# Sandwich layer (attention, then a tensor-train ffn): two weight loads moved within GpSimd's order, and the static orders planned again

## What was changed

bo and wo are now issued in front of `rotp` (0, 0) instead of (1, 1). In `plan`, an ffn job that has not begun is held back once all `av` are placed and while a wo job is still to come; `full` is 1, so that TensorE may leave the half-height mode to run a full-height job; and `ktd`, `qtd` and `xtd` are taken to last 6500 ns before 60,000 ns. All orders come from the plan made with these values.

```diff
-    kn = dict(look=300, early=4, full=0, q=0.0, w=4.2, f=6.2)
+    kn = dict(look=300, early=4, full=1, q=0.0, w=4.2, f=6.2)
...
             if n >= NTILES * n_half:
                 continue
+            if what == "ffn" and a_next == n_avs and pos["wo"] < NTILES * 2:
+                continue
             g, nb = divmod(n, n_half)
...
         for what, n_half in (("qkv", 3), ("wo", 2), ("ffn", 2)):
+            if what == "ffn" and a_next == n_avs and pos["wo"] < NTILES * 2:
+                continue
             g, nb = divmod(pos[what], n_half)
...
                 if name in ("load", "xr") and t < 62000:
                     dur = 9500
+                elif name in ("ktd", "qtd", "xtd") and t < 60000:
+                    dur = 6500
                 order[e].append((name,) + idx)
...
-                if ev == ("rotp", 1, 1):
+                if ev == ("rotp", 0, 0):
                     p.dma_start(out=bob[:], in_=bass.AP(bo_t, 0, [[0, 128], [1, 1024]])).then_inc(s_bo, 16)
                     for c in (0, 4):
                         p.dma_start(out=bass.AP(wo, c * 1024, [[8 * 1024, 128], [1024, 4], [1, 1024]]),
```

## The program it belongs to

```python
# attention: 16 query heads, 4 key/value heads of 64, causal, rotary on q and k
x = x + _layernorm(_L0_attn_ref(_layernorm(x), Wq, bq, Wk, bk, Wv, bv, Wo, bo))
#   ... out = softmax(q @ k.T / 8, causal) @ v ; return out @ Wo + bo
# ffn: complex product with W_real, W_imag (512 x 512), each unfolded from G1, G2
x = x + _layernorm(_L0_ffn_ref(_layernorm(x), G1_R, G2_R, G1_I, G2_I, bias_real, bias_imag))
```

## Baseline

| what | value |
|---|---|
| time before, median of 3 runs (lowest to highest) | 866.48 us (866.27 to 867.99) |
| the profiled execution: its own time, and its span | 866.08 us, 864.5 us |
| spans of the 8 cores | 850.1 to 864.5 us |
| busy share of TensorE / ScalarE / VectorE / GpSimd | 89% / 72% / 68% / 59% |
| bo and the two wo loads issued on core 1 | 58.83 to 61.00 us |
| `xf` loads, issue to landing, first 90 us, median | 4.5 us |
| GpSimd's two parts of `rotp` (0, 0) | 42.20 to 45.40 us |
| VectorE near the end: idle from 832.81 (`ag2` of the last tile) to 839.53 (`fe` of tile 30) | 6.72 us |
| filler products behind the last wo job | 830.12 to 837.62 us |

### Profiler output for the unedited kernel

The page is one execution under the profiler, slowest core; times in us unless marked ns, Lnnn a source line. Parts: engine busy times, 40 slices in busy tenths (PEclk is TensorE's granted clock), DMA queues, the critical chain, the costliest instruction groups (busy, mean ns, idle before and its releaser), DMA issues.

```text
span 864.5 us, 27399 instructions; the slowest of 8 cores (850.1 to 864.5 us)
## 1 busy us (share of the span) xinstructions
PE 767.6 (89%) x9241; PEld 426.3 (49%) x9241; DVE 589.5 (68%) x1352; ACT 622.2 (72%) x686; POOL 510.0 (59%) x753
## 2 busy tenths in 40 slices
PE   2574899998998999989999989998999999999983
PEld 2232454544554555555555545554555555555441
DVE  5674698967576675666667988678677665675553
ACT  3010565797897999979996657977899989999900
POOL 5374698866656374655448788567555454544322
PEclk9896899999999999999999999999999999999996
DMA  9649479836264645543736566538342452353201
GB/s 167 115 87 159 77 130 188 143 110 151 61 122 93 118 111 103 103 96 84 124 91 117 140 169 132 99 83 167 85 93 60 102 109 58 77 99 111 62 26 49
DMA packets 155703, 92.27 MB, mean 107 GB/s; under 512 B 138480, under 2 KB 141712, under 8 KB 155568
## 3 DMA queue, kind: packets, MB, share of 16 engines
q1 hardware_dynamic: 150912, 84.70, 45.9%
q0 software_dynamic: 4656, 5.82, 4.6%
HBM read 45.33 MB, written 16.78 MB: 72 GB/s over the span
## 4 chain that ended last, share of the span: by engine, by line
PE 55%; issue 11%; POOL 11%; DMA 10%; DVE 7%; ACT 3%; SPq 1%; DVEq 0%; POOLq 0%; ACTq 0%
PE dn_ps L783 30%; PE dn_ps L923 11%; PE s_ps L900 10%; DMA xt_s<-xb 7%; POOL rot L1368 3%; DMA xf<-x 2%; ACT e_s L1293 2%; POOL e_s L1376 2%; DVE st L967 1%; DVE pb L1074 1%; PE s_ps L873 1%; POOL xb L1341 1%; POOL x1b L1458 1%; DMA ctxs<-wlast 1%; DMA ctxt<-ctxs 1%
## 5 line engine op out<-in xcount | busy, mean ns | idle before, releaser
L1293 ACT ACTIVATE e_s<-s_ps,cbias 128x1024 bf16<-128x1024 f32 x544 | 565.3, 1119 | 133.9 <-PE s_ps L900 132.8
L783 PE MATMUL dn_ps<-wqkv_s,xt_s 64*128 64x512 bf16 (+1 forms) x1425 | 312.5, 391 | 23.3 <-DMA xt_s<-xb 12.7
L783 PE MATMUL dn_ps<-wo_s,ctxt 64*128 64x512 bf16 (+1 forms) x1000 | 251.9, 378 | 2.2 <-DVE ctxt L1012 1.0
L783 PE MATMUL dn_ps<-wffn_s,x1t 64*128 64x512 bf16 (+1 forms) x937 | 225.4, 380 | 3.4 <-DVE ctxs L1124 1.9
L900 PE MATMUL s_ps<-qt_s,kt_s 64*128 64x512 bf16 x1088 | 213.0, 383 | 5.0 <-ACT e_s L1293 4.4
L923 PEld LDWEIGHTS dn_ps<-v_s,e_s 128*128 128x128 bf16 x4220 | 145.9, 98 | 93.9 <-issue 92.8
L923 PE MATMUL dn_ps<-v_s,e_s 128*128 128x65 bf16 x4220 | 173.4, 194 | 15.7 <-POOL e_s L1376 4.1
L783 PEld LDWEIGHTS dn_ps<-wqkv_s,xt_s 64*128 64x128 bf16 (+1 forms) x1425 | 111.7, 97 | 92.8 <-issue 39.8
L1368 POOL TENSOR_TENSOR rot<-pa,pb 128x256 bf16<-128x256 f32 (+1 forms) x96 | 80.6, 839 | 81.2 <-DVE pb L1074 80.4
L1376 POOL TENSOR_SCALAR_AFFINE_SELECT e_s<-e_s 128x512 bf16<-128x512 bf16 x128 | 86.7, 699 | 52.7 <-ACT e_s L1293 52.6
L783 PEld LDWEIGHTS dn_ps<-wo_s,ctxt 64*128 64x128 bf16 (+1 forms) x1000 | 87.4, 94 | 45.8 <-issue 6.8
(11 more groups left out here) (104 smaller groups left out, 722.0 us busy)
## 6 DMA issues: line engine op xcount, KB each, us to landing
xf<-x SPq DMA_DIRECT2D x32, 512.0 KB, 4.4
xr<-x SPq DMA_DIRECT2D x32, 512.0 KB, 4.1
y<-x1f SPq DMA_DIRECT2D x31, 512.0 KB, 3.1
wqkv_s<-wqkv POOLq DMA_DIRECT2D x6, 512.0 KB, 18.4
wo_s<-wo POOLq DMA_DIRECT2D x2, 1024.0 KB, 23.1
bob<-bo POOLq DMA_DIRECT2D x1, 512.0 KB, 15.4
y<-x1f SPq DMA_DIRECT2D x2, 256.0 KB, 2.1
ctxt<-ctxs SPq DMA_TRANSPOSE x31, 3.7
```

Source lines behind the costliest of these rows:

```text
L783: mm = t.matmul(f32_of(job), src, w[rows, m * width + nb * 512:m * width + (nb + 1) * 512], start=start, stop=stop, tile_position=(at, 0))
L1293: a.activation(out=bass.AP(esb, ea, [[E_WIDTH, 128], [eb - ea, 2], [1, 512]]), in_=bass.AP(ps, o, [[2048, 128], [512, 2], [1, 512]]), func ...
```

## A guess before measuring

The prediction took the DMA engines to bound the start: 14 us off the chain, less 3 for x loads and 2 for later costs, gives 9 us and 857.5 us, with 849 to 866 holding it 8 times in 10.

## Measured

New time over old: 0.9721, so faster.

| | before | after |
|---|---|---|
| time, median of 4 runs (lowest to highest) | 866.38 us (864.18 to 867.99) | 842.45 us (839.17 to 844.22) |
| ratio, 95% interval | | 0.9721 (0.9679 to 0.9763) |
| profiled execution: slowest core, its span | core 1, 864.5 us | core 4, 839.2 us |
| on that core: bo and the two wo loads issued | 58.83 to 61.00 us | 29.41 to 31.56 us |
| the last of them landed | 86.0 us | 51.8 us |

The account below looks back on a forecast made before the run.

Parts of the forecast that it names:

- the DMA engines bound the start: Start, to about 85 us: xb transposes of tiles 3 and 4 take 15.19 and 12.54 us, sharing the engines with wo and bo.
- the loads would go out at 42 us and land by about 66 us: Start: bo and wo, issued at 59 us before, move into a stretch from 40 to 50 us with DMA share 0.16.
- the two x loads feared for: Tiles 3 and 4, issued about 42 and 50 us: beside wo, 10 to 15 us in place of 4.5; xb 3 us later.
- The sum for the start: Some 14 us off the chain, less 3 for x loads and 2 for later costs: 9 us gained.
- later stretches: After the start: ScalarE's bound stretches and different orders cost, say, 2 us of the gain.
- The end should hardly move: Tail: VectorE's 6.72 us of idling for tile 30's ffn, behind 7.5 us of filler, stays.
- the held-back ffn jobs don't cure it: Tail: holding back ffn jobs leaves VectorE's 6.72 us of idling for tile 30's ffn in place.
- an earlier start reaches the end: After the start: TensorE is 90% busy or more, so the gain should last, less about 2 us.
- The way to slower: x loads lose the transposes' gain; tile 29's ffn, 3.6 us, behind the last wo grows the tail: about 870 us; slower 0.10.

## Afterwards

### Why the prediction was wrong in size

The kernel went from 866.38 to 842.45 us, 24 us, where 9 us were forecast. Two causes were shown in the old kernel. Issuing the loads of wo and bo early, and nothing else, took it to 0.9846 of its time (853.92 us). Changing only VectorE's and GpSimd's order of small steps at the end took it to 0.9903 (861.27 us). Both together gave 0.9755, against 0.9721 for the whole change, so these two make up nearly all of the gain: DMA transposes that TensorE waits for no longer run beside bulk loads, and VectorE no longer stands in front of a step whose data comes late. (Below, the end of ScalarE's n-th exponential of 544 is the mark of progress, and the tail is what follows the last, each a mean of eight cores.)

- **That the DMA engines bound the start, because transposes of xb ran beside wo and bo: right.** With only the loads moved, two transposes of 15.19 and 12.54 us on the chain of waits became one of 4.86 us. The Trainium skill, "DMA: Bandwidth & Descriptors", section "Issuing engines are not separate DMA queues", says that transfers started by different engines interleave on the same 16 DMA engines. The trace agrees: the two transposes that SyncE issued at 58 and 75 us, while GpSimd's loads were in flight until 86 us, were the slow ones; the four in the changed kernel, all issued after wo had landed, took 4.0 to 6.3 us.
- **That the loads would go out at 42 us and land by about 66 us: wrong, and the first step that failed.** They went out at 29.4 to 31.6 us and had landed at 51.8 us. The operations read as `rotp` (0, 0), which the loads now stand ahead of, were those of `rotp` (0, 1); the right ones began at 33.8 us. So the loads met neither the transposes, issued at 57.0 and 67.7 us, nor the load of xr, which took 5.4 us and not 15.6. Of the two x loads feared for, only the one issued at 40.4 us ran beside wo for its whole length, and took 9.1 us; the next, at 49.0 us, took 5.4.
- **The sum for the start, 14 us off the chain less 3 for slower x loads and 2 for later stretches, 9 us: mis-sized by that.** The transposes were put at 8 and 6 us, because they were to meet the end of wo; 4.86 us of one remained on the chain with only the loads moved. That brought the 6th exponential forward by 12.7 us (91.3 to 78.6) and the last by 10.8 us, 13 us of the time.
- **"The end should hardly move": this is the step that failed most.** The costly stall was named rightly: VectorE idles 6.72 us for tile 30's ffn behind 7.5 us of filler. That the held-back ffn jobs don't cure it was right too: with or without that condition the plan's orders are identical. But orders made anew were taken as a small cost, when the order was what made the stall. In the new orders tile 30's ffn lies ahead of the last `av`, so nothing of it stands in front of the last tile's steps, and the tail fell from 44.0 to 33.0 us. Taking the 6500 ns out of `plan` brought back a stall of 7.26 us and a tail of 44 to 46 us. Moving only the small steps in the old order cut the tail to 35.7 us. The forecast left out 11 us.
- **That an earlier start reaches the end: right.** With the loads moved alone, 12.7 us at the 6th exponential were still 10.8 us at the last.
- **The way to slower, with tile 29's ffn left behind the last wo: did not come.** The new plan had run further ahead by then, not less far.

How the start's gain divides between the early loads and the new orders stays open. With the loads put back in the new orders the kernel took 857.51 us, ratio 0.9885. But in each of its executions some cores ran at a lower granted clock, which no core of the changed kernel did in its four; the cores that kept their clock had a mean span of 840.5 us, against 835.0 for the changed kernel and 860.2 for the one before. So in the new orders the early loads are worth 5.5 us at equal clocks, in the old ones 12.3 (860.2 to 847.9). Whether the late loads bring the lower clock about was not tried.

### What to carry to other kernels

When all orders are planned anew, a small edit to the planner is a change to the whole kernel: find the stalls that exist only because of an order, and take each as something that may vanish or appear. Look in the trace for an idle gap right behind a step of the last tile that is ended by another tile's product. A planner that gives filler no time can put such a step where it seems free; here VectorE stood 6.72 us behind 7.5 us of filler that the plan didn't know (no run gave the plan that time). Before a step's place is used to tell when something will be issued, find the step in the trace by its shape and not only by its engine. And a bulk load belongs where the DMA share is low, even if its data is needed much later, because what it delays is the small transfer that someone waits for.

### What the runs showed of the hardware

A DMA transpose pays for bulk loads beside it. In the kernel before, with wo in flight, the second transpose of xb took 10.1 to 14.0 us on the eight cores; in the changed kernel, after wo had landed, 3.5 to 6.3 us. The other direction is less clear: the second wo load took 18.5 to 25.8 us on the eight cores before and 20.6 to 22.1 us after, so the 23.1 and 17.6 us of the table above are largely a matter of the core.

The clock has a part in the tail. In the kernel before TensorE idled 9.0 or 9.1 us ahead of the last transpose on every core; its 8 products then took 1.01 us and the 16 of the ffn behind them 4.50 to 5.32 us, and on core 1 the granted clock from 850 to 857 us was 0.67, a mean between the levels of 1.2 and 2.4 GHz. In the changed kernel it idled 1.9 us, and they took 0.61 and 3.61 us (on the six cores with all 16 recorded). So an estimated 1.3 to 2.1 of the 11 us are the clock, which the shorter wait saves besides.

The changed kernel's core 4 lost the clock in another place: its last wo products took 4.94 us for 15 records, at a granted clock of 0.66 from 812 to 817 us, where six other cores took 3.61 us for 16. TensorE had idled 1.93 us just before on core 4 and 1.56 to 1.78 us on the others. The tail was 34.4 us on core 4, and 32.7 to 32.8 us on the others.

With the loads put back in the new orders, all eight cores of the profiled execution show a granted clock of 0.81 from 100 to 200 us, a long, busy stretch; core 7:

```profile
100.00:150.00 50.00, 49.67 (x502) 24.14 (x502) 43.04 (x110) 28.41 (x36) 38.97 (x61) 0.81 0.72 150
150.00:200.00 50.00, 49.18 (x552) 26.45 (x550) 38.32 (x94) 39.62 (x43) 35.47 (x55) 0.81 0.57 114
200.00:280.00 80.00, 79.52 (x940) 41.94 (x938) 52.43 (x125) 69.03 (x71) 43.77 (x69) 0.88 0.50 108
280.00:320.00 40.00, 39.61 (x484) 20.89 (x479) 30.33 (x72) 37.75 (x43) 25.05 (x39) 1.00 0.55 115
```

TensorE is over 98% busy there, so this is not the low level of an idle engine. The Trainium skill, "TensorE: Matmul & The Clock Gate", section "Seeing it yourself", describes a third state of 81.2%, set by a current limit for a whole die. The rows agree with the level, though not with the whole die: in another execution of this kernel cores 6 and 7 had a mean granted clock of 0.945 and 0.946, while cores 4 and 5 of the same die stood at 0.978. The state ended under the same load: from 280 to 320 us TensorE was as busy, at 1.00.
